# A recommendation network on one Trainium2 core: the first 512 embedding rows put together from upper halves and bytes, and two copies of a stack sent ahead of the other two

## The chip, the cores and the metric

The kernel runs on one core of one Trainium2 chip, and alone on it. A core has five engines with instruction streams of their own: TensorE (PE in the rows; PEld is its loading of weights), VectorE (DVE), ScalarE (ACT), GpSimd (POOL) and SyncE (SP). They meet through semaphores. Sixteen DMA engines move the data. The metric is the device time of one execution in microseconds (us), lower is better.

## The reference

For 2048 samples, each with 24 fields, a row of 32 values is looked up per field. Each of the 276 pairs of fields gives a bilinear product of 32 values, once from the plain rows and once from rows scaled by a small gate network; one long matrix product, two normalised layers and a sigmoid follow.

```
idx = x + OFFSETS[None, :]                 # 24 fields, 1000 rows each
e = emb[idx]                               # (B, 24, 32)
z = e.mean(axis=2)
a = relu(z @ se_w1.T);  A = relu(a @ se_w2.T)
v = e * A[:, :, None]
p(t) = (einsum('bpe,pef->bpf', t[:, I], bl_W) + bl_b) * t[:, J]      # 276 pairs (I, J)
h = bn_relu(concat(p(e), p(v)) @ w1 + b1, g1, be1)
h = bn_relu(h @ w2 + b2, g2, be2)
out = sigmoid(h @ w3 + b3)
```

## The kernel before

The samples are worked in four chunks of 512 (n = 0 to 3). The 24 fields make six blocks J of four fields; a block, transposed, is 128 partitions (four fields by 32 values) by 512 samples, and lies in `EV[.., slot, 0, :]`. The gated copy lies in `EV[.., slot, 1, :]`.

**Main part.** For each field i that stands first in pairs, `build_stack` (L405 to L413) lets SyncE copy four 32-partition pieces into a 128-partition tile `stack`: two times the rounded (high) part of the field's rows, two times the remainder (low). ScalarE makes the high part of a block (`high`, L713), VectorE the low part (`low`, L840). TensorE multiplies the stack by `pairW` (L532), VectorE adds a bias and multiplies by the partner block (L859), TensorE contracts with `mlpW` (L546). There are 69 such groups per chunk. The group with number 10 needs a `swap` (L421), a copy from SBUF to SBUF that SyncE issues behind the first four stacks.

**Rows of the chunks 1 to 3** come by indirect DMAs of GpSimd. **Rows of chunk 0** are picked by TensorE, which is the stage that the change touches. Block by block (`load_table`, L356) the four tables of 1000 rows come to SBUF as 125 partitions by 4 x 8 rows. TensorE spreads the row numbers of a field over 125 partitions (`spread_rows`), ScalarE takes them as fp16 (`take_spread`, L666), VectorE compares them with the row names of step k = 0 to 7 (L810) and gets a 0/1 matrix `hots`; TensorE multiplies table parts by it. So that nothing is lost in bfloat16, a table is cut into three parts: the upper half of each word as it stands, and two remainders by two subtractions on VectorE (`cut_table`, L797 and L799). All three add up in one PSUM bank. ScalarE copies two blocks at a time to EV (`take_rows`, L686).

All loads, from the tables and the weights to the stacks, are issued by SyncE on one queue, in the order of the program: `xs`, table 0, `gate_down`, table 1, the raw pair weights, `up`, tables 2 to 5, `pair_bias`, sixteen copies into `pairW` (L377 wait for `hi_w`, L381 for `lo_w`), two pieces of `mlpW` (L386), four small ones, two stacks, a piece of `mlpW`, a stack, a piece, a stack, the swap, two copies into `mix`, further stacks. `hi_w` is ScalarE's rounding of the raw pair weights (L723), `lo_w` VectorE's remainder (L814).

Of the kernel before, what the change touches and what calls it, by code (L numbers as in the profile page):

```python
# [7 lines left out]
I32 = mybir.dt.int32  # L8
F16 = mybir.dt.float16
BF16 = mybir.dt.bfloat16  # L10
ALU = mybir.AluOpType
ACT = mybir.ActivationFunctionType
# [3 lines left out]
CB = 512  # L16
# [15 lines left out]
HOT_SLOTS = 4  # L32
SPREAD_SLOTS = 2


# [114 lines left out]
def build(nc, x, emb, pair_weights, mlp_weights, biases, down, up, vectors1, vectors2, second, third, out):  # L150
# [62 lines left out]
    with ExitStack() as ctx:  # L213
# [47 lines left out]
        spare_mlp = mlpW[:].rearrange("p g a m -> p (g a m)")[0:VP]  # L261
        spare_ev = EV[:, 6:9, :, :].rearrange("p j s b -> p (j s b)")[0:VP, WP:]
# [3 lines left out]
        rests = [spare_mlp[:, (NB + k) * TABLE:(NB + k + 1) * TABLE] for k in range(PART_SLOTS)]  # L266
        lows_at = (NB + PART_SLOTS) * TABLE
        lows = [spare_mlp[:, lows_at:lows_at + TABLE // 2].bitcast(BF16), spare_ev[:, 0:TABLE // 2].bitcast(BF16)]
        hots = [spare_hl[0:VP, k * HOT // 2:(k + 1) * HOT // 2].bitcast(BF16) for k in range(HOT_SLOTS)]
# [6 lines left out]
        def upper(words):  # L276

            return words.bitcast(BF16).rearrange("p (n two) -> p n two", two=2)[:, :, 1]

        act1 = HL[:, 0, 0, :, :].bitcast(F32)  # L280
# [32 lines left out]
        table_in = [sem(f"table_in{J}") for J in range(NB)]  # L313
        rest_done, parts_ready = sem("rest_done"), sem("parts_ready")
        spread_done, spread_ready = sem("spread_done"), sem("spread_ready")
# [37 lines left out]
        def _(sp):  # L353
# [141 lines left out]
        def _(pe):  # L495
# [9 lines left out]
            def gate_hidden(k, n):  # L505
                pe.wait_ge(en_ready, n * NPAIR + k + 1)
# [52 lines left out]
            def wait_taken(step):  # L559

                n, kind, k = step
                if kind == "group":
                    pe.wait_ge(q_done, n * NG + k + 1)
                elif kind == "rows":
                    pe.wait_ge(en_ready, (n + 1) * NPAIR + k + 1)
                else:
                    pe.wait_ge(vn_ready, (n + 1) * NPAIR + k + 1)

            pe.wait_ge(ident_done, 1)
            pe.wait_ge(x_floated, 1)
# [3 lines left out]

            def spread_rows(u):

                if u:
                    pe.wait_ge(spread_ready, u)  # L580
                for k in range(2):
                    f = 2 * u + k
                    mm = nc.tensor.matmul(Y[2][0:VP, k, :], field_pick[:, f:f + 1].to_broadcast([F, VP]), x_turned,  # L583
                                          start=True, stop=True)
                mm.then_inc(spread_done, 1)

            def pick_rows(J):
                slot = (J // 2) % 2
                pe.wait_ge(parts_ready, J + 1)
                if J == 4:  # L590
                    pe.wait_ge(en_ready, 1)
                parts = (upper(tables[J]), upper(rests[J % PART_SLOTS]), lows[J % PART_SLOTS])
                for k in range(PICK):
                    if k % 4 == 0 and J + 1 < NB:
                        spread_rows(2 * (J + 1) + k // 4)
                    pe.wait_ge(hot_ready, J * PICK + k + 1)
                    for a, part in enumerate(parts):
                        for r in range(FIELDS_PER_BLOCK):
                            at = (r * PICK + k) * E
                            mm = nc.tensor.matmul(Y[slot][r * E:(r + 1) * E, J % 2, :], part[:, at:at + E],  # L600
                                                  hots[(J * PICK + k) % HOT_SLOTS][:, r * CB:(r + 1) * CB],
                                                  start=(k == 0 and a == 0), stop=(k == PICK - 1 and a == len(parts) - 1))
                    mm.then_inc(hot_used, 1)

            pe.wait_ge(pick_ready, 1)
            pe.wait_ge(x_turned_ready, 1)
            spread_rows(0)
            spread_rows(1)
            for k in range(NPAIR):
# [47 lines left out]
        def _(act):  # L657
            act.wait_ge(x_rows_done, 1)
            nc.scalar.copy(x_turned, Y[1][0:F, 0, :]).then_inc(x_turned_ready, 1)

            def take_spread(u):
                J, k = u // 2, u % 2
                act.wait_ge(spread_done, u + 1)
                if J >= SPREAD_SLOTS:
                    act.wait_ge(hot_ready, PICK * (J - SPREAD_SLOTS + 1))
                nc.scalar.copy(spread_x[J % SPREAD_SLOTS][:, k * 2 * CB:(k + 1) * 2 * CB],  # L666
                               Y[2][0:VP].rearrange("p s b -> p (s b)")).then_inc(spread_ready, 1)

            def take_rows(k, slot, n):
                if n == 0:  # L670
                    act.wait_ge(hot_used, 2 * PICK * (k + 1))
                else:
                    act.wait_ge(t_done, (n - 1) * NPAIR + k + 1)
                for J in (2 * k, 2 * k + 1):
# [44 lines left out]

            for J in range(NB):  # L720
                if J == 2:
                    act.wait_ge(w_in, 16)
                    nc.scalar.copy(w_high, w_low).then_inc(hi_w, 1)  # L723
                    act.wait_ge(up_in, 16)
                    nc.scalar.copy(gate_up[:], up_raw).then_inc(hi_up, 1)
                take_spread(2 * J)
                take_spread(2 * J + 1)
                if J == 3:
                    take_rows(0, 0, 0)
                if J == 5:  # L730
                    take_rows(1, 1, 0)
            take_rows(2, 0, 0)
            hidden(0)
# [45 lines left out]
        def _(dve):  # L779
# [10 lines left out]

            def cut_table(J):

                dve.wait_ge(table_in[J], 16)
                if J >= PART_SLOTS:
                    dve.wait_ge(hot_used, PICK * (J - PART_SLOTS + 1))
                table, rest = tables[J], rests[J % PART_SLOTS]
                nc.vector.tensor_tensor(rest, table, upper(table), ALU.subtract).then_inc(rest_done, 1)  # L797
                dve.wait_ge(rest_done, J + 1)
                nc.vector.tensor_tensor(lows[J % PART_SLOTS], rest, upper(rest), ALU.subtract).then_inc(parts_ready, 1)  # L799

            cut_table(0)
            for J in range(NB):
                dve.wait_ge(spread_ready, 2 * (J + 1))
                for k in range(PICK):
                    at = J * PICK + k
                    if k == 4 and J + 1 < NB:
                        cut_table(J + 1)
# [4 lines left out]
                if J == 1:  # L812
                    dve.wait_ge(hi_w, 1)
                    nc.vector.tensor_tensor(w_low.bitcast(F32R), w_low, w_high.bitcast(F32), ALU.subtract).then_inc(lo_w, 1)  # L814
            dve.wait_ge(hi_up, 1)
            for q in (1, 3):
                part = gate_up[q * E:(q + 1) * E, :]
                nc.vector.tensor_tensor(part, up_raw[q * E:(q + 1) * E, :], part.bitcast(F32), ALU.subtract
                                        ).then_inc(up_ready, 1)

            def sum_hidden(n):
# [134 lines left out]
```

## Time and profile before

| | |
|---|---|
| time, median of 3 runs (all) | 552.98 us (551.3 to 553.27) |
| the profiled execution | 554.35 us, span 552.5 us |
| mean granted clock of TensorE | 0.981 |
| busy: TensorE, VectorE, GpSimd, ScalarE | 506.6, 449.4, 287.2, 72.7 us |
| first product of the main part (L532) | begins at 82.55 us |

The span is what the profile covers, from its first to its last instruction; 1.85 us of the profiled execution lie around it. All sums are made against 554.35 us. Three runs differ by 2 us.

### The profile page before, as it was taken

What the parts mean: (1) busy time and instruction counts of PE and PEld (TensorE: products, weight loads), DVE (VectorE), ACT (ScalarE), POOL (GpSimd) and SP (SyncE); (2) the same over time, 40 slices, a digit from 0 to 9 for tenths busy, and PEclk for the clock granted to TensorE, in tenths of its full rate; (3) what the DMA queues carried; (4) which work ended last, traced back from release to release, by engine and by line L of the source; (5) the groups of instructions that cost most, each with busy time, mean ns of one, the idle gap of its engine ahead of it and who ended that gap; (6) DMA issues with size and microseconds to landing.
All of it is one profiled execution on the core that took longest, in us unless ns stands there. A gap on an engine that the chain in (4) does not pass through costs nothing.

```text
span 552.5 us, 6959 instructions
## 1 busy us (share of the span) xinstructions
PE 506.6 (92%) x2510; PEld 214.9 (39%) x2510; DVE 449.4 (81%) x419; ACT 72.7 (13%) x83; POOL 287.2 (52%) x297
## 2 busy tenths in 40 slices
PE   3879629899998989999999899999999999999997
PEld 1223214344443444444434334444434344444443
DVE  4799737778969968879889797878889888899864
ACT  3423310010020001010020012010120200000005
POOL 5787777777777777777777777773000000000000
PEclk9989958999999999999999999999999999999999
DMA  6479989927545694365555855365557761655720
GB/s 147 148 165 207 209 204 241 201 48 181 137 108 118 173 209 123 81 150 120 133 126 132 210 124 148 80 147 131 123 115 166 167 153 42 159 123 134 174 65 1
DMA packets 49295, 77.70 MB, mean 141 GB/s; under 512 B 14514, under 2 KB 22122, under 8 KB 48110
## 3 DMA queue, kind: packets, MB, share of 16 engines
q1 hardware_dynamic: 40046, 72.53, 56.0%
q0 software_dynamic: 9216, 4.74, 4.4%
q8 instruction: 20, 0.33, 0.3%
q14 instruction: 13, 0.11, 0.1%
HBM read 14.30 MB, written 0.01 MB: 26 GB/s over the span
## 4 chain that ended last, share of the span: by engine, by line
PE 74%; DVE 9%; DMA 7%; SPq 6%; ACT 2%; issue 1%; DVEq 0%; ACTq 0%
PE sums L546 42%; PE Y L532 26%; SPq L412 4%; DMA mlpW<-in_emb 3%; DMA EV<-EV 3%; DVE HL L810 3%; DVE Q L859 3%; PE Y L600 1%; PE sums L510 1%; PE Y L501 1%; DMA stack<-HL 1%; PE Y L519 1%; DVE mlpW L797 1%; SPq L366 1%; DVE EV L814 0%
## 5 line engine op out<-in xcount | busy, mean ns | idle before, releaser
L859 DVE SCALAR_TENSOR_TENSOR Q<-Y,pair_bias,EV 128x1024 f32<-128x1024 f32 x264 | 324.6, 1277 | 67.8 <-PE Y L532 41.5
L485 POOL DMA_INDIRECT nat<-in_emb,xs x288 | 285.2, 990 | 87.8 <-issue 86.8
L546 PE MATMUL sums<-Q,mlpW 128*64 128x512 f32 x1104 | 259.0, 601 | 0.0
L532 PE MATMUL Y<-stack,pairW 128*128 128x512 f32 x624 | 177.8, 417 | 19.5 <-issue 10.2
L532 PEld LDWEIGHTS Y<-stack,pairW 128*128 128x128 f32 x624 | 108.9, 190 | 119.8 <-issue 75.5
L546 PEld LDWEIGHTS sums<-Q,mlpW 128*64 128x64 f32 x1104 | 70.4, 136 | 139.4 <-issue 127.2
L713 ACT CAST HL<-EV 128x1024 fp32r<-128x1024 f32 x24 | 25.0, 1046 | 172.6 <-DMA stack<-HL 154.4
L600 PE MATMUL Y<-HL,mlpW 125*32 125x512 bf16 x480 | 35.2, 417 | 6.6 <-DVE HL L810 6.6
L810 DVE TENSOR_SCALAR HL<-Q,H 125x2048 bf16<-125x2048 f16 x48 | 32.7, 749 | 0.0
L686 ACT COPY EV<-Y 128x1024 f32<-128x1024 f32 x12 | 12.2, 1014 | 141.4 <-PE Y L501 108.9
L840 DVE TENSOR_TENSOR HL<-EV,HL 128x1024 fp32r<-128x1024 f32 x24 | 29.2, 1216 | 1.1 <-ACT HL L713 1.1
L600 PEld LDWEIGHTS Y<-HL,mlpW 125*32 125x32 bf16 x480 | 10.8, 103 | 26.8 <-DVE HL L810 18.9
L717 ACT ACTIVATE EV<-sums,vec 64x512 f32<-64x512 f32 x4 | 2.7, 683 | 107.0 <-PE sums L546 107.0
L834 DVE SCALAR_TENSOR_TENSOR EV<-Y,EV 128x1024 f32<-128x1024 f32 x12 | 14.5, 1215 | 2.8 <-PE Y L519 2.8
L666 ACT CAST Q<-Y 125x1024 f16<-125x1024 f32 x12 | 12.1, 1012 | 32.1 <-PE Y L583 32.1
L859 DVE SCALAR_TENSOR_TENSOR Q<-Y,pair_bias,mix 128x1024 f32<-128x1024 f32 x12 | 15.3, 1276 | 1.1 <-PE Y L532 1.1
L519 PE MATMUL Y<-a_stack,gate_up 128*128 128x512 f32 x24 | 9.1, 483 | 6.9 <-DVE a_stack L828 4.9
L797 DVE TENSOR_TENSOR mlpW<-mlpW 125x1024 f32<-125x1024 f32 x6 | 7.3, 1215 | 6.5 <-DMA mlpW<-in_emb 6.5
L510 PE MATMUL sums<-EV,gate_down 128*3 128x512 f32 x48 | 12.3, 592 | 0.3 <-ACT EV L686 0.3
L583 PE MATMUL Y<-H 24*125 24x512 f16 x24 | 9.0, 461 | 3.4 <-DVE mlpW L799 1.6
L600 PE MATMUL Y<-HL,EV 125*32 125x512 bf16 x96 | 9.9, 400 | 0.0
L501 PE MATMUL Y<-ident,nat 128*128 128x128 f32 x72 | 9.6, 276 | 0.3 <-DVE Q L859 0.3
(63 smaller groups left out, 93.3 us busy)
## 6 DMA issues: line engine op xcount, KB each, us to landing
stack<-HL SPq DMA_DIRECT2D x368, 128.0 KB
mix<-EV SPq DMA_DIRECT2D x24, 256.0 KB, 3.8
nat<-in_emb,xs POOLq DMA_INDIRECT x288
mlpW<-in_mlp_weights SPq DMA_DIRECT2D x3, 1088.0 KB, 18.0
EV<-EV SPq DMA_DIRECT2D x24, 128.0 KB, 2.3
mlpW<-in_emb SPq DMA_DIRECT2D x6, 500.0 KB
pairW<-Q SPq DMA_DIRECT2D x8, 320.0 KB, 9.0
pairW<-EV SPq DMA_DIRECT2D x8, 320.0 KB, 14.4
```

The lines of the kernel that those rows point to most:

```text
L412: sp.dma_start(stack[q * E:(q + 1) * E, slot, :, :].bitcast(F32), HL[r * E:(r + 1) * E, I % 2, :, q % 2, :].bitcast(F32)).then_inc(stack_i ...
L485: nc.gpsimd.indirect_dma_start(nat[:, nat_slot(J, n), t, r * E:(r + 1) * E], None, emb, bass.IndirectOffsetOnAxis(ap=xs[:, n * TB + t, f:f ...
L501: mm = nc.tensor.transpose(Y[slot][:, J % 2, t * PARTS:(t + 1) * PARTS], nat[:, nat_slot(J, n), t, :], ident[:])
L510: mm = nc.tensor.matmul(to, gate_down[:, J, :], EV[:, ev_slot(J, n), 0, :], start=(k == 0), stop=(k == NPAIR - 1))
L519: mm = nc.tensor.matmul(Y[slot][:, J % 2, :], gate_up[:, J * PARTS:(J + 1) * PARTS], a_stack[:], start=True, stop=True)
L532: mm = nc.tensor.matmul(Y[slot][:, s, :], pairW[:, tile * PARTS:(tile + 1) * PARTS], stack[:, field_at(i, n)[1], s, :], start=(k == 0), st ...
L546: mm = nc.tensor.matmul(acc(n)[s * M1:(s + 1) * M1, :], mlpW[:, g, s, :], Q[:, where, s, :], start=(g == 0), stop=(g == NG - 1))
L600: mm = nc.tensor.matmul(Y[slot][r * E:(r + 1) * E, J % 2, :], part[:, at:at + E], hots[(J * PICK + k) % HOT_SLOTS][:, r * CB:(r + 1) * CB] ...
L713: nc.scalar.copy(HL[:, J % 2, :, 0, :], EV[:, ev_slot(J, n), :, :]).then_inc(hi_ready, 1)
L810: nc.vector.tensor_scalar(hots[at % HOT_SLOTS], spread_x[J % SPREAD_SLOTS], row_names[:, k:k + 1], None, ALU.is_equal).then_inc(hot_ready, 1)
L840: nc.vector.tensor_tensor(HL[:, J % 2, :, 1, :], EV[:, ev_slot(J, n), :, :], HL[:, J % 2, :, 0, :].bitcast(F32), ALU.subtract).then_inc(lo ...
L859: nc.vector.scalar_tensor_tensor(out=Q[:, at % Q_SLOTS, :, :], in0=Y[slot][:], scalar=pair_bias[:, g:g + 1], in1=second, op0=ALU.add, op1= ...
```

## The change

1. The table's lower 16 bits are no longer made into two float remainders. `cut_table` moves to ScalarE: from each word byte 1 (times 256) and byte 0 (times 1) are written as bfloat16 integers. The upper halves add up in one PSUM bank, the two byte parts in another; ScalarE casts the second to an integer in EV (`take_lower`), VectorE joins both by a bitwise or (`make_whole`).
2. Row numbers are spread and taken field by field (24 pieces of 512) in place of two fields at a time (12 of 1024).
3. VectorE's `lo_w` stands behind the comparisons of block 2, before behind those of block 1. ScalarE's `hi_w` stands behind the cut of table 2, `hi_up` behind that of table 4.
4. `build_stack` waits for the high part first, issues its two copies, and waits for the low part only ahead of the other two.
5. TensorE multiplies zeros ahead of the first stage (`warm_up`, 13 matmuls).

```
-                pe.wait_ge(parts_ready, J + 1)
-                parts = (upper(tables[J]), upper(rests[J % PART_SLOTS]), lows[J % PART_SLOTS])
+                pe.wait_ge(parts_ready, 2 * (J + 1))
+                parts = ((upper_bank, upper(tables[J]), True, True),
+                         (lower_bank, lower[J % PART_SLOTS][:, 0, :], True, False),
+                         (lower_bank, lower[J % PART_SLOTS][:, 1, :], False, True))
...
+            def cut_table(J):
+                act.wait_ge(table_in[J], 16)
+                if J >= PART_SLOTS:
+                    act.wait_ge(hot_used, PICK * (J - PART_SLOTS + 1))
+                for to, (k, worth) in enumerate(((1, 256.0), (0, 1.0))):
+                    nc.scalar.activation(lower[J % PART_SLOTS][:, to, :], byte_of(tables[J], k), ACT.Copy, scale=worth
+                                         ).then_inc(parts_ready, 1)
+            def take_lower(J):
+                act.wait_ge(hot_used, PICK * (J + 1))
+                nc.scalar.copy(EV[:, ev_slot(J, 0), 0, :].bitcast(I32), Y[J % 2][:, 1, :]).then_inc(lower_taken, 1)
...
+            def make_whole(J):
+                dve.wait_ge(lower_taken, J + 1)
+                rows_of = EV[:, ev_slot(J, 0), 0, :].bitcast(I32)
+                done = nc.vector.tensor_tensor(rows_of, Y[J % 2][:, 0, :].bitcast(I32), rows_of, ALU.bitwise_or)
...
-                sp.wait_ge(lo_ready, n * NB + I + 1)
...
-                for q in range(4):
+                sp.wait_ge(hi_ready, n * NB + I + 1)
+                for q in (0, 2, 1, 3):
+                    if q == 1:
+                        sp.wait_ge(lo_ready, n * NB + I + 1)
```

On VectorE, the first stage of the kernel before, blocks 0 to 3: L797 and L799 cut a table, L810 are the comparisons, L814 is `lo_w`.

```order
L797 TENSOR_TENSOR mlpW<-mlpW 125x1024
L799 TENSOR_TENSOR EV<-mlpW 125x1024
L810 TENSOR_SCALAR HL<-Q,H 125x2048 x8
L797 TENSOR_TENSOR mlpW<-mlpW 125x1024
L799 TENSOR_TENSOR mlpW<-mlpW 125x1024
L810 TENSOR_SCALAR HL<-Q,H 125x2048 x4
L814 TENSOR_TENSOR EV<-EV,Q 128x2560
L810 TENSOR_SCALAR HL<-Q,H 125x2048 x4
```

The same stretch of the changed kernel: L842 are the comparisons, L831 is `make_whole`, L846 is `lo_w`.

```order
L842 TENSOR_SCALAR HL<-Q,H 125x2048 x12
L831 TENSOR_TENSOR EV<-Y,EV 128x512
L842 TENSOR_SCALAR HL<-Q,H 125x2048 x8
L831 TENSOR_TENSOR EV<-Y,EV 128x512
L842 TENSOR_SCALAR HL<-Q,H 125x2048 x4
L846 TENSOR_TENSOR EV<-EV,Q 128x2560
L842 TENSOR_SCALAR HL<-Q,H 125x2048 x4
```

Two instructions of 1024 elements per block have left VectorE, one of 512 has come, and `lo_w` has moved behind one block more.

On ScalarE, changed kernel, the blocks 1 to 3: L686 takes spread row numbers, L695 cuts a table, L701 is `take_lower`, L763 is `hi_w`. Before, this stretch held per block two copies of 1024 elements and nothing else but `hi_w`, `hi_up` and `take_rows`.

```order
L695 ACTIVATE mlpW<-mlpW 125x1024 x2
L701 CAST EV<-Y 128x512
L686 CAST Q<-Y 125x512 x4
L695 ACTIVATE mlpW<-mlpW 125x1024 x2
L763 CAST Q<-EV 128x2560
L701 CAST EV<-Y 128x512
L686 CAST Q<-Y 125x512 x4
L695 ACTIVATE mlpW<-mlpW 125x1024 x2
```

Seven instructions per block stand here now, and `hi_w` between the cut of table 2 and the row numbers of block 3.

On SyncE's queue the loads and copies stand in the same order before and after; in the changed kernel the first stack and the second read as follows.

```order
L407 DMA w3s<-in_third 128x4
L419 DMA stack<-HL 32x2x512 [waits hi_ready]
L419 DMA stack<-HL 32x2x512
L419 DMA stack<-HL 32x2x512 [waits lo_ready]
L419 DMA stack<-HL 32x2x512
```

Only the wait for the low part has moved, from the first to the third copy of a stack.

## Rows read from the trace of the kernel before

**Rows 1.** Busy time by stretch: from:to, length, engines, PEclk, DMA share, GB/s.

```profile
18.00:32.00 14.00, 10.90 (x146) 4.04 (x148) 13.17 (x16) 6.10 (x5) 10.95 (x11) 0.88 0.38 128
34.00:70.00 36.00, 27.91 (x403) 9.86 (x396) 31.41 (x42) 10.44 (x13) 27.77 (x28) 0.98 1.03 203
72.00:76.00 4.00, 0.36 (x1) 0.00 (x0) 2.98 (x3) 0.99 (x1) 3.17 (x3) 0.50 0.46 157
104.00:108.00 4.00, 4.00 (x18) 1.54 (x18) 3.30 (x4) 0.00 (x0) 3.08 (x4) 1.00 1.07 222
200.00:300.00 100.00, 98.67 (x422) 42.27 (x418) 85.25 (x73) 12.16 (x14) 76.22 (x79) 1.00 0.54 128
```

**Rows 2.** Chain that ended last, first 110 us: start, us, what.

```profile
8.78 16.18 DMA mlpW<-in_emb
...
54.24 8.23 PE Y L600 x142
...
73.03 1.24 DVE HL L840
74.28 0.70 SPq L412
...
86.47 15.91 DMA EV<-EV
```

**Rows 3.** Timeline 82 to 104.6 us, TensorE and VectorE: start, us, instruction, [idle before].

```profile
82.55 3.73 PE L532 MATMUL Y<-stack,pairW 128*128 128x512 f32 x8 [10.19 <-issue]
...
100.67 1.20 PE L532 MATMUL Y<-stack,pairW 128*128 128x512 f32 x4
103.75 0.73 PE L532 MATMUL Y<-stack,pairW 128*128 128x512 f32 x2 [1.88 <-DVE Q L859]
...
102.41 2.48 DVE L859 SCALAR_TENSOR_TENSOR Q<-Y,pair_bias,EV 128x1024 f32<-128x1024 f32 x2 [3.32 <-DMA EV<-EV]
```

**Rows 4.** Groups by line, first 64 us: busy us, mean ns, idle before.

```profile
L810 DVE TENSOR_SCALAR HL<-Q,H 125x2048 bf16<-125x2048 f16 x48 | 32.7, 749 | 0.0
L666 ACT CAST Q<-Y 125x1024 f16<-125x1024 f32 x12 | 12.1, 1012 | 32.1 <-PE Y L583 32.1
...
L797 DVE TENSOR_TENSOR mlpW<-mlpW 125x1024 f32<-125x1024 f32 x6 | 7.3, 1215 | 6.5 <-DMA mlpW<-in_emb 6.5
...
L814 DVE TENSOR_TENSOR EV<-EV,Q 128x2560 fp32r<-128x2560 f32 x1 | 2.8, 2806 | 0.0
...
L723 ACT CAST Q<-EV 128x2560 fp32r<-128x2560 f32 x1 | 2.3, 2338 | 0.3 <-DMA EV<-in_pair_weights 0.3
```

**Rows 5.** Timeline of the first stage: one spread pair, two steps; two small operations behind.

```profile
22.35 0.64 PE L583 MATMUL Y<-H 24*125 24x512 f16 x2
22.92 0.62 PE L600 MATMUL Y<-HL,mlpW 125*32 125x512 bf16 x8
...
23.58 0.61 PE L600 MATMUL Y<-HL,mlpW 125*32 125x512 bf16 x8
...
64.63 0.57 ACT L694 COPY EV<-sums 3x512 f32<-3x512 f32 x1 [1.13 <-PE sums L510]
65.24 0.69 DVE L823 TENSOR_TENSOR EV<-sums,EV 3x512 f32<-3x512 f32 x1 [1.72 <-ACT EV L694]
```

**Rows 6.** Timeline, SyncE's queue: start, us of issuing, what, count.

```profile
32.71 1.24 SPq L377 DMA_DIRECT2D pairW<-Q  x2
33.99 3.03 SPq L381 DMA_DIRECT2D pairW<-EV  x2
...
62.05 0.43 SPq L402 DMA_DIRECT2D w3s<-in_third  x1
```

**Rows 7.** DMAs issued from 57 to 59 us: count, KB each, median us to landing.

```profile
mlpW<-in_mlp_weights SPq DMA_DIRECT2D x2, 1088.0 KB, 19.6
```

**Rows 8.** SyncE's waits, 280 to 320 us (total, times, longest); TensorE's wait there.

```profile
SPq L412 <- DVE HL L840: 0.3, 1, 0.3
...
313.48 1.16 PE L532 MATMUL Y<-stack,pairW 128*128 128x512 f32 x4 [1.35 <-DMA stack<-HL]
```

More of the change, by code:

```diff
@@ L265, in build @@
         tables = [spare_mlp[:, k * TABLE:(k + 1) * TABLE] for k in range(NB)]
-        rests = [spare_mlp[:, (NB + k) * TABLE:(NB + k + 1) * TABLE] for k in range(PART_SLOTS)]
-        lows_at = (NB + PART_SLOTS) * TABLE
-        lows = [spare_mlp[:, lows_at:lows_at + TABLE // 2].bitcast(BF16), spare_ev[:, 0:TABLE // 2].bitcast(BF16)]
+        lower = [spare_mlp[:, (NB + k) * TABLE:(NB + k + 1) * TABLE].bitcast(BF16).rearrange("p (two n) -> p two n", two=2)
+                 for k in range(PART_SLOTS)]
         hots = [spare_hl[0:VP, k * HOT // 2:(k + 1) * HOT // 2].bitcast(BF16) for k in range(HOT_SLOTS)]
@@ L278, in upper, with byte_of @@
             return words.bitcast(BF16).rearrange("p (n two) -> p n two", two=2)[:, :, 1]
+        def byte_of(words, k):
+            return words.bitcast(U8).rearrange("p (n four) -> p n four", four=4)[:, :, k]
         act1 = HL[:, 0, 0, :, :].bitcast(F32)
@@ L564, in wait_taken, with warm_up @@
                 elif kind == "rows":
-                    pe.wait_ge(en_ready, (n + 1) * NPAIR + k + 1)
+                    pe.wait_ge(en_ready, n * NPAIR + k + 1)
                 else:
                     pe.wait_ge(vn_ready, (n + 1) * NPAIR + k + 1)
+            def warm_up(times):
+                for _ in range(times):
+                    nc.tensor.matmul(Y[0][:, 0, :], a_stack[:, 0:PARTS], a_stack[:], start=True, stop=True)
+            pe.wait_ge(a_clear, 1)
+            warm_up(4)
             pe.wait_ge(ident_done, 1)
@@ L575, in _, with spread_rows @@
             mm.then_inc(x_rows_done, 1)
[L577 to L585, printed above, removed]
-            def pick_rows(J):
-                slot = (J // 2) % 2
-                pe.wait_ge(parts_ready, J + 1)
-                if J == 4:
-                    pe.wait_ge(en_ready, 1)
-                parts = (upper(tables[J]), upper(rests[J % PART_SLOTS]), lows[J % PART_SLOTS])
+            def spread_rows(f):
+                if f >= 2:
+                    pe.wait_ge(spread_ready, f - 1)
+                nc.tensor.matmul(Y[2][0:VP, f % 2, :], field_pick[:, f:f + 1].to_broadcast([F, VP]), x_turned,
+                                 start=True, stop=True).then_inc(spread_done, 1)
@@ L596, in pick_rows @@
                     pe.wait_ge(hot_ready, J * PICK + k + 1)
-                    for a, part in enumerate(parts):
+                    for bank, part, begins, ends in parts:
                         for r in range(FIELDS_PER_BLOCK):
                             at = (r * PICK + k) * E
-                            mm = nc.tensor.matmul(Y[slot][r * E:(r + 1) * E, J % 2, :], part[:, at:at + E],
+                            mm = nc.tensor.matmul(bank[r * E:(r + 1) * E, :], part[:, at:at + E],
                                                   hots[(J * PICK + k) % HOT_SLOTS][:, r * CB:(r + 1) * CB],
-                                                  start=(k == 0 and a == 0), stop=(k == PICK - 1 and a == len(parts) - 1))
+                                                  start=(k == 0 and begins), stop=(k == PICK - 1 and ends))
@@ L603, in pick_rows @@
                     mm.then_inc(hot_used, 1)
+            warm_up(1)
             pe.wait_ge(pick_ready, 1)
             pe.wait_ge(x_turned_ready, 1)
-            spread_rows(0)
-            spread_rows(1)
+            for r in range(FIELDS_PER_BLOCK):
+                spread_rows(r)
+            warm_up(8)
             for k in range(NPAIR):
@@ L718, in move_halves @@
                                      ).then_inc(halves_moved, 1)
-            for J in range(NB):
-                if J == 2:
+            for r in range(FIELDS_PER_BLOCK):
+                take_spread(r)
+            cut_table(0)
+            for J in range(NB - 1):
+                if J:
+                    take_lower(J - 1)
+                for r in range(FIELDS_PER_BLOCK):
+                    take_spread(FIELDS_PER_BLOCK * (J + 1) + r)
+                cut_table(J + 1)
+                if J == 1:
                     act.wait_ge(w_in, 16)
                     nc.scalar.copy(w_high, w_low).then_inc(hi_w, 1)
+                if J == 3:
                     act.wait_ge(up_in, 16)
                     nc.scalar.copy(gate_up[:], up_raw).then_inc(hi_up, 1)
[L726 to L732, printed above, removed]
+            take_lower(NB - 2)
+            take_lower(NB - 1)
             hidden(0)
@@ L789, in _ @@
             dve.wait_ge(names_ready, 1)
[L791 to L801, printed above, removed]
+            def make_whole(J):
+                dve.wait_ge(lower_taken, J + 1)
+                rows_of = EV[:, ev_slot(J, 0), 0, :].bitcast(I32)
+                done = nc.vector.tensor_tensor(rows_of, Y[J % 2][:, 0, :].bitcast(I32), rows_of, ALU.bitwise_or)
+                done.then_inc(row_whole, 1)
             for J in range(NB):
-                dve.wait_ge(spread_ready, 2 * (J + 1))
+                dve.wait_ge(spread_ready, FIELDS_PER_BLOCK * (J + 1))
                 for k in range(PICK):
                     at = J * PICK + k
-                    if k == 4 and J + 1 < NB:
-                        cut_table(J + 1)
+                    if k == 4 and J:
+                        make_whole(J - 1)
                     if at >= HOT_SLOTS:
@@ L819, in _ @@
                                         ).then_inc(up_ready, 1)
+            make_whole(NB - 1)
             def sum_hidden(n):
```

35 lines of the change are left out of this document (20 added, 15 removed).

## The prediction

> **What bounds the kernel now.** I read the table of stretches first, to see which resource is full where; then the chain that ended last, through the first 110 us; then the timeline where that chain ends in a transfer. From 104 us on TensorE is the bound: in 200 to 300 us it is busy for 98.67 of 100 us [rows 1]. So the change, which rebuilds the first stage, is worth what it moves at the point where TensorE starts to run without a break. The chain shows the picking of chunk 0 up to 62.47 us (54.24 + 8.23), then the gates, the low part of block 0 until 74.27 us, and the issue of the first stack at 74.28 us [rows 2]. It looks as if a shorter first stage would shift all that follows. But then the chain enters one transfer for 15.91 us: the swap, issued at 86.47 us, landed near 102.4 us [rows 2], and VectorE had waited for it for 3.32 us, TensorE for VectorE 1.88 us [rows 3]. A copy of 128 KB doesn't take 16 us by itself; it stood in the queue. The DMA engines are full from 34 to 70 us (share 1.03) and full again at 104 to 108 us (1.07) [rows 1]. What decides is how far the queue has come, not when the stacks are issued.
>
> **Some DMA engines are later than others.** From 18 to 32 us nearly nothing but tables is under way, and the DMA share is 0.38 at 128 GB/s: some 6 of 16 engines' worth, gathers included [rows 1]. The tables lie on few engines. These then get their sixteenth of the `pairW` and `mlpW` traffic on top, and are behind by the end of it. The share in 72 to 76 us shows this: 0.46 [rows 1], while the two `mlpW` pieces issued from 57.02 us on land only 19.6 us later in the median [rows 7]. Most engines are done and have nothing (the stacks are not issued yet); the late ones still work off the weights.
>
> The Trainium skill says how many engines a transfer gets (DMA: Bandwidth & Descriptors, section on why a DMA increments its semaphore by 16): the largest number up to 16 that divides the slowest dimension on both sides. By this rule a table of 125 partitions goes over 5 engines. The share of 0.38 agrees. If tables were spread over all sixteen, no engine would be late, and the rival "room in the queue" below would be the forecast.
>
> **The first stage.** Before, a block costs VectorE eight comparisons, 32.7 / 48 x 8 = 5.45 us, and two cuts of 1.22 us: 7.9 us [rows 4]. After, it is 5.45 us and one `make_whole`, which the trace does not show; the nearest is L823, two sources, one in PSUM, 512 elements: 0.69 us [rows 5]. Its bounds are zero and 1.22 us (L797, twice the elements [rows 4]); I take 0.69: 6.1 us. TensorE needs 8 steps of 0.66 us (23.58 - 22.92) and four spreads at half of 0.57 us (22.92 - 22.35): 6.4 us [rows 5]. ScalarE gets four row-number copies and a `take_lower` of 512 elements, near 0.57 us each by L694 [rows 5], at most 1.01 us by L666 [rows 4], and two byte cuts of 1024 elements, near 1.01 us by L666. That is 4.9 us a block, 7.1 us at the upper bound. So TensorE paces it at 6.4 us where VectorE paced it at 7.9 us.
>
> Table 2 lands at 24.96 us (8.78 + 16.18 [rows 2]); the cut makes it 27.0 us. Three blocks at 6.4 us and the last at 6.1 us end at 52.3 us if nothing holds them. Two things do: ScalarE's `hi_w`, 2.34 us [rows 4], now stands ahead of the row numbers of block 3, and VectorE's `lo_w`, 2.8 us [rows 4], ahead of its comparisons; TensorE waits for some 3.2 us in all, at most 5.1 us. I take 55.5 us against 62.47 us; the bounds are 52.3 us and 27.0 + 4 x 7.1 + 5.1 = 60.5 us. Then `make_whole` of the last block waits behind `up`'s two remainders of 768 elements on VectorE, at L797's pace 0.9 us each [rows 4], where before a copy on ScalarE followed at once; this takes 1 us back. Then two copies of each stack wait only for the high part, 1.24 us earlier (L840 [rows 2]). The first stack is issued near 67 us in place of 74.28 us; bounds 63.9 and 72.1 us. SyncE is free by then (its last small load is out at 62.48 us [rows 6]).
>
> The warm-up matmuls lie under the wait for `xs` and for table 0, and cost nothing that later work sees. `lo_w` comes near 36.3 us, and SyncE's third copy into `pairW`, issued at 33.99 us [rows 6], waits for it. The engines that hold the tables have work until then: three tables of 500 KB follow table 2, at 128 GB/s 4.0 us each [rows 1], and the first two copies another 1.9 us (40 KB an engine at the 21.3 GB/s worked out below): until 38.9 us. `lo_w` costs what it exceeds that; with block 2 picked at twice the step it would come near 37.4 us, so I take nothing.
>
> **What becomes of the 7 us.** Whatever the first stage gains within its bounds, the stacks are now issued by 72.1 us, and the time from 72 to 76 us, in which most engines had nothing, is filled with them. The late engines, which carry the last piece of each stack and of the swap too, aren't helped by it: their queue holds the same bytes in the same order. They lose by it. In 72 to 76 us a busy engine moves 157 / (16 x 0.46) = 21.3 GB/s; when all work on stacks, 222 / (16 x 1.07) = 13.0 GB/s [rows 1]. In those 4 us a late engine had moved 85 KB, and will move 52 KB; the missing 33 KB cost 2.5 us at 13.0 GB/s. So the first stack lands up to 2.5 us later than at 82.55 us, and the swap as well, if nothing is given back. Some is: the other engines run out of work earlier ahead of the stacks of block 1, which wait for VectorE, and leave the late ones alone again. I take +1.5 us, between 0 (nobody takes the spare time) and +2.5. A gain is bounded too: group 10's own product ends at 101.87 us (100.67 + 1.20), only 0.54 us ahead of the swap [rows 3], and it hangs on the first stack, which the late engines bring. So at best -0.5 us.
>
> **Later chunks.** The earlier wait in `build_stack` helps where SyncE stands at the low part while TensorE needs the stack. At the one place where TensorE waits for a stack, 1.35 us at 313.48 us, SyncE's wait for VectorE's low part is 0.3 us in all [rows 8]. I take -0.3 us; the bounds are 0 and -1.35 us.
>
> **Sum.** 554.35 + 1.5 - 0.3 = 555.55 us for an execution like the profiled one. This execution is 1.37 us above the median, so 552.98 + 1.2 = 554.2 us. From the bounds alone: -0.5 - 1.35 = -1.85, 551.1 us; +2.5, 555.5 us.
>
> **Rivals.**
> - *Room in the queue.* The stacks land as early as they are issued, and all shifts by 7.2 us: 545.8 us. For it speaks the chain, in which the first stage is a plain sequence; against it the shares of 1.03 and 0.46 and the swap's 15.91 us. Chance 0.08, with 0.05 more for a part of it beyond 0.5%.
> - *The late engines fall behind further (slower).* Nothing is given back, and the eleven others, 4 us ahead, put the mix copies and block 1's stacks into the way too. Another 1.2 us of lost time alone makes +3.7 - 0.3: 556.4 us. It decides from a swap landing at 105.5 us on. For it: each engine gets an even part when all are busy, and the five never get a stretch alone. Chance 0.17.
> - *ScalarE becomes the bound of the first stage (slower).* If a byte cut took 3 us, a block would be 2.9 + 6.0 = 8.9 us, and the stage would end near 27 + 35.6 + 5.1 + 2 = 69.7 us, 7 us late; the stacks would be issued at 80 us and the start lost 3 to 4 us: 556.5 us. It decides from a stack issue after some 77 us. The trace speaks against it: ScalarE's 1.01 us for 1024 elements is less than VectorE's 1.22 us [rows 4]. [...] Chance 0.06.
> - *The spare time isn't taken*, as the stage gets no shorter or SyncE's queue is full: 552.7 us, -0.3 us. Chance 0.10.
>
> **Chances.** The likeliest case has 0.54, and its own range, 551.1 to 555.5 us. A change of 0.5%, 2.8 us, is about what a measurement of this kernel can tell. Faster by more: 0.13 (the first rival and its part). Slower by more: 0.17 + 0.06 = 0.23. The rest, 0.64, is within. The range for 8 in 10 reaches into the slower cases and a little below the bounds: 550.6 to 556.6 us.
>
> **What would show it.** Right: the picking ends near 55.5 us, stacks are issued near 67 us, the DMA share at 72 to 76 us is near 1, yet the first L532 begins at 82.5 to 85 us, and the swap lands at 102 to 105 us. Wrong: the first L532 begins before 81 us (the queue had room), or L695 takes more than 2 us (ScalarE), or the swap lands before 101 us.

## The result, and the profile after

| | before | changed |
|---|---|---|
| median of 20 executions each | 553.05 us (550.83 to 556.19) | 553.59 us (546.12 to 556.82) |
| ratio on record, with 95% interval | | 0.9945 [0.9918, 0.9972] |
| the profiled execution, its span | 554.35 us, 552.5 us | 555.25 us, 553.4 us |

The ratio on record says 0.55% faster, where the prediction had 554.2 us and "within 0.5%". The two medians don't say so: the ratio uses only executions within 1.5% of a kernel's fastest, and one of 546.12 us puts that bound at 554.3 us for the changed kernel, which leaves out its ten slowest and none of the other's. The means over all 20 are 552.92 us for the changed kernel and 553.03 us for the kernel before. In these executions the changed kernel spreads more (standard deviation 3.0 us against 1.5 us). Measured again, below, it is at 0.9988, and has a standard deviation of 1.6 us. Over both measurements it is 0.3 us faster in the mean, with a standard error of 0.5 us: no change that can be told, and not the +1.2 us of the sum. The profile after is of one of its longer executions.

The profile after, first the table of stretches (from:to, length, busy time of PE, PEld, DVE, ACT, POOL, granted clock, DMA share, GB/s), to be read against [rows 1]:

```profile
18.00:32.00 14.00, 12.07 (x176) 4.71 (x172) 11.19 (x18) 9.84 (x14) 10.95 (x11) 1.00 0.40 129
34.00:70.00 36.00, 25.80 (x338) 10.70 (x330) 29.11 (x38) 15.24 (x23) 28.38 (x26) 0.88 1.03 200
72.00:76.00 4.00, 0.00 (x0) 0.00 (x0) 0.00 (x0) 0.00 (x0) 2.84 (x4) 0.50 1.04 240
104.00:108.00 4.00, 4.00 (x19) 1.54 (x18) 3.54 (x3) 0.00 (x0) 3.03 (x4) 1.00 0.70 193
200.00:300.00 100.00, 98.69 (x421) 42.24 (x421) 83.97 (x72) 12.18 (x14) 76.23 (x79) 1.00 0.55 131
```

The hole at 72 to 76 us is filled (0.46 before, 1.04 now). In these 4 us no engine that computes but GpSimd does anything, while the DMA engines are full. The timeline of the changed kernel shows what is waited for (start, length, instruction, idle time before it):

```profile
55.95 1.03 PE L520 MATMUL sums<-EV,gate_down 128*3 128x512 f32 x4
84.91 3.77 PE L542 MATMUL Y<-stack,pairW 128*128 128x512 f32 x8 [18.24 <-issue]
103.05 1.66 PE L542 MATMUL Y<-stack,pairW 128*128 128x512 f32 x6
104.64 2.79 PE L556 MATMUL sums<-Q,mlpW 128*64 128x512 f32 x12
36.27 1.14 SPq L386 DMA_DIRECT2D pairW<-EV  x2
56.33 3.26 SPq L391 DMA_DIRECT2D mlpW<-in_mlp_weights  x2
67.33 7.01 SPq L419 DMA_DIRECT2D stack<-HL  x8
98.99 3.67 DVE L892 SCALAR_TENSOR_TENSOR Q<-Y,pair_bias,EV 128x1024 f32<-128x1024 f32 x3 [1.92 <-PE sums L556]
82.81 1.04 ACT L744 CAST HL<-EV 128x1024 fp32r<-128x1024 f32 x1 [15.51 <-DMA w3s<-in_third]
```

The picking ends at 55.95 us where it ended at 62.47 us, and the first stack is issued at 67.33 us instead of 74.28 us [rows 2]: 7 us are won. The first product begins at 84.91 us instead of 82.55 us [rows 3]: the 7 us are gone, and 2.4 us more. TensorE had then stood idle for 18.24 us, for which the profile names no releaser (`issue`); ScalarE had stood idle for 15.51 us behind a small load (`w3s`) in the same queue. By group 10 the two kernels are level again: the sums begin at 104.64 us, where they began 0.66 us after 103.75 us [rows 3], as VectorE no longer stands for the swap.

What the first stage costs, by groups of lines up to 64 us (busy us, mean ns, idle time before), against [rows 4]:

```profile
L842 DVE TENSOR_SCALAR HL<-Q,H 125x2048 bf16<-125x2048 f16 x48 | 34.1, 764 | 8.2 <-ACT Q L686 4.4 <-PE Y L618 3.1 <-issue 0.4
L695 ACT ACTIVATE mlpW<-mlpW 125x1024 bf16<-125x1024 uint8 x12 | 12.0, 1054 | 1.4 <-DMA mlpW<-in_emb 1.4
L831 DVE TENSOR_TENSOR EV<-Y,EV 128x512 int32<-128x512 int32 x6 | 4.1, 681 | 2.4 <-ACT EV L701 2.4
L846 DVE TENSOR_TENSOR EV<-EV,Q 128x2560 fp32r<-128x2560 f32 x1 | 2.8, 2817 | 0.0
```

A byte cut is 1.05 us, as a word cut on VectorE had been 1.22 us, and `make_whole` 0.68 us. The pieces of `mlpW` issued from 55 to 60 us land later than in [rows 7] (count, KB each, median us to landing):

```profile
mlpW<-in_mlp_weights SPq DMA_DIRECT2D x2, 1088.0 KB, 21.6
```

SyncE's waits from 280 to 320 us, beside [rows 8] (total, times, longest):

```profile
SPq L419 <- PE Y L542: 13.8, 7, 6.8
```

SyncE's wait of 0.3 us for VectorE's low part between 280 and 320 us is gone. TensorE's wait for a stack there is 0.92 us instead of 1.35 us. The prediction took this for the one place of its kind. The same wait stands a chunk earlier, in the kernel before put down to VectorE,

```profile
197.64 1.18 PE L532 MATMUL Y<-stack,pairW 128*128 128x512 f32 x4 [1.63 <-DVE Q L859]
```

and in the changed kernel to the stack:

```profile
198.95 1.16 PE L542 MATMUL Y<-stack,pairW 128*128 128x512 f32 x4 [1.44 <-DMA stack<-HL]
314.37 1.16 PE L542 MATMUL Y<-stack,pairW 128*128 128x512 f32 x4 [0.92 <-DMA stack<-HL]
```

### The profile page after: what moved, and what is told of

Same layout as the page of the kernel before. It is cut to its first block, busy times and chain, and to the rows that moved or that the text cites. A ratio compares the mean times of both kernels' runs of the same rounds, so it can differ in the third digit from the quotient of the medians.

```text
span 553.4 us, 7015 instructions
## 1 busy us (share of the span) xinstructions
PE 510.4 (92%) x2523; PEld 220.3 (40%) x2523; DVE 440.4 (80%) x413; ACT 85.6 (15%) x110; POOL 285.0 (51%) x297
## 4 chain that ended last, share of the span: by engine, by line
PE 75%; issue 3%; DVE 3%; SPq 3%; DMA 2%; ACT 1%; DVEq 0%; ACTq 0%
PE sums L556 43%; PE Y L542 28%; SPq L419 3%; DVE Q L892 2%; DMA stack<-HL 2%; PE Y L508 2%; PE sums L520 1%; PE Y L529 1%; PE Y L667 0%; ACT L804 0%; DVE EV L867 0%; SPq L428 0%; ACT HL L811 0%; ACT HL L800 0%; ACT HL L806 0%
## 5 line engine op out<-in xcount | busy, mean ns | idle before, releaser
L842 DVE TENSOR_SCALAR HL<-Q,H 125x2048 bf16<-125x2048 f16 x48 | 34.1, 764 | 8.2 <-ACT Q L686 4.4
L618 PE MATMUL Y<-HL,mlpW 125*32 125x512 bf16 x576 | 33.9, 380 | 1.1 <-DVE HL L842 1.1
L717 ACT COPY EV<-Y 128x1024 f32<-128x1024 f32 x9 | 9.1, 1013 | 141.1 <-PE Y L508 113.4
L618 PEld LDWEIGHTS Y<-HL,mlpW 125*32 125x32 bf16 x576 | 14.1, 96 | 18.1 <-DVE HL L842 4.0
L686 ACT CAST Q<-Y 125x512 f16<-125x512 f32 x24 | 13.4, 589 | 10.9 <-PE Y L598 10.9
L695 ACT ACTIVATE mlpW<-mlpW 125x1024 bf16<-125x1024 uint8 x12 | 12.0, 1054 | 1.4 <-DMA mlpW<-in_emb 1.4
L529 PEld LDWEIGHTS Y<-a_stack,gate_up 128*128 128x128 f32 x24 | 4.9, 232 | 12.1 <-issue 8.4
```

What stands on the lines that cost most here:

```text
L529: mm = nc.tensor.matmul(Y[slot][:, J % 2, :], gate_up[:, J * PARTS:(J + 1) * PARTS], a_stack[:], start=True, stop=True)
L618: mm = nc.tensor.matmul(bank[r * E:(r + 1) * E, :], part[:, at:at + E], hots[(J * PICK + k) % HOT_SLOTS][:, r * CB:(r + 1) * CB], start=(k ...
```

## The experiments

All were timed over 12 executions (6 for the kernels with even tables), against 23 to 35 of the kernel before on the same chip. Two numbers are given for each: the ratio with its interval, and the mean of all executions against the mean of all 171 executions of the kernel before, on several chips, 553.05 us, with the standard error of that difference.

**The changed kernel again (e1).** No edit.

> The changed kernel once more, unedited, for its spread and for a trace of one of its shorter executions. Its first 20 executions lie between 546.1 and 556.8 us, those of the kernel before between 550.8 and 556.2 us. Theory A (the first product waits for a few late DMA engines, and the early stacks cost them 2.4 us, which the swap gives back): in every execution the first L542 begins at 82.5 to 85 us, and the executions differ behind it; median within 1 us of the kernel before. Theory B (in the shorter executions the late engines are less late): a trace of a short execution shows the first L542 at 78 to 81 us, by as much earlier as the execution is shorter. Theory C (spread alone): both kernels have the same median and no stage of a short execution stands out.

Ratio 0.9988 [0.9963, 1.0013], -0.5 ± 0.5 us; with the first 20 executions -0.3 ± 0.5 us. So there is no difference that can be told. Its profiled execution (551.73 us) looks otherwise at the front. Its timeline:

```profile
67.54 5.85 SPq L419 DMA_DIRECT2D stack<-HL  x8
81.10 4.71 PE L542 MATMUL Y<-stack,pairW 128*128 128x512 f32 x10 [14.22 <-issue]
98.31 1.28 DVE L892 SCALAR_TENSOR_TENSOR Q<-Y,pair_bias,EV 128x1024 f32<-128x1024 f32 x1 [0.67 <-DMA EV<-EV]
```

The stack is issued at the same time, but the first product begins 3.8 us earlier, and the swap is there at 98.3 us. So theory A fell; theory B fits, as this execution is 3.5 us shorter than the one profiled first. The queue varies that much from one execution to the next, and no single profile of the front is to be trusted to 2 us.

**Even tables (e2 in the changed kernel, e3 in the kernel before).** Each table is loaded in two pieces, so that it lies on more DMA engines:

```
+ for some in (slice(0, 112), slice(112, VP)):
+     sp.dma_start(tables[J][some]..., emb[...][some]).then_inc(table_in[J], 16)
```

> The changed kernel, each table loaded by two transfers, 112 partitions and 13, in place of one of 125. Theory A: the tables' 3 MB no longer lie on a few engines, nobody is late, and the queue has room: tables land by some 20 us, the first L542 begins at 70 to 75 us in place of 84.9, and all behind it shifts: 10 to 13 us faster, near 541 us. Rival (the queue is full by its bytes as a whole, not by a few engines): first L542 not before 81 us, within 3 us of the changed kernel.

> The kernel before with the same split of the table loads. Theory A: the first stage is then what the first product waits for, 2 to 4 us shorter as the tables come earlier; stacks issued near 71 us, first L532 near 75 us in place of 82.55, 6 to 8 us faster than the kernel before, and 4 to 6 us slower than the changed kernel with even tables: the first stage's gain, which the queue had swallowed. Rival (bytes as a whole): no change within 3 us, and no difference to the changed kernel with even tables.

Measured: changed 0.9786 [0.9745, 0.9828], -10.8 ± 0.9 us; before 0.9894 [0.9853, 0.9935], -5.2 ± 0.7 us (6 to 8 us expected). The changed kernel with even tables, timeline:

```profile
57.12 3.11 SPq L392 DMA_DIRECT2D mlpW<-in_mlp_weights  x2
67.86 5.43 SPq L420 DMA_DIRECT2D stack<-HL  x8
72.85 3.58 PE L543 MATMUL Y<-stack,pairW 128*128 128x512 f32 x8 [5.65 <-issue]
```

its stretch in which the changed kernel had stood still:

```profile
72.00:76.00 4.00, 3.15 (x7) 2.25 (x8) 1.75 (x2) 0.00 (x0) 3.08 (x4) 0.52 0.88 206
```

its DMAs issued from 56 to 60 us (count, KB each, median us to landing):

```profile
mlpW<-in_mlp_weights SPq DMA_DIRECT2D x2, 1088.0 KB, 9.1
```

and the kernel before with even tables, timeline:

```profile
71.00 5.18 SPq L413 DMA_DIRECT2D stack<-HL  x8
76.14 3.55 PE L533 MATMUL Y<-stack,pairW 128*128 128x512 f32 x8 [7.06 <-issue]
```

The changed kernel issues its first stack as late as without the split (67.86 and 67.33 us), so the picking is no faster; yet the product begins 8 to 12 us earlier. From issue to product it takes 5.0 and 5.1 us with even tables, and without them 17.6 us (the profile after), 13.6 us (e1) and 8.3 us (before). A `mlpW` piece lands after 9.1 us in place of 21.6 us, though it is issued at the same time (57.12 and 56.33 us). The queue behind uneven tables is what swallowed the 7 us. Whether a few late engines hold it up or a backlog of all, these two runs don't separate: even tables also move more in the first 18 us (241 GB/s against 159 GB/s).

By the Trainium skill (DMA: Bandwidth & Descriptors, section on why a DMA increments its semaphore by 16) the split puts 112 partitions on 16 engines and 13 on 13. The traces agree: in the first 18 us the DMA share is 0.95 with the split and 0.67 without.

**The new order of a stack's copies alone, in the kernel before (e4), for the first chunk alone (e6), for the later ones alone (e7).** The edit of e4 is the changed `build_stack`:

```
- sp.wait_ge(lo_ready, n * NB + I + 1)
+ sp.wait_ge(hi_ready, n * NB + I + 1)
- for q in range(4):
+ for q in (0, 2, 1, 3):
+     if q == 1:
+         sp.wait_ge(lo_ready, n * NB + I + 1)
```

> The kernel before with the new build_stack alone (high part first). Theory A: under 0.5 us either way, as the first stack is issued 1.2 us earlier into a queue that is not done, and later stacks wait for slots. Rival (the change's gain in its shorter executions comes from the later chunks' stacks): 2 to 4 us faster, TensorE's waits in 150 to 200 and 260 to 315 us shorter.

> The kernel before with the new order of copies for the first chunk's fields alone. Theory R1 (the reorder gains at the front, where the first copy goes from 74.28 to about 73.1 us and the swap is no longer waited for): ratio about 0.996, 550.6 us, first product about 80.6 us instead of 82.55. Rival R2 (it gains in the later chunks' waits for a stack's copies): ratio 0.999 to 1.000, 552.4 us.

> The kernel before with the new order of copies for all chunks but the first. R1: ratio 0.999 (the waits near 197 and 313 us, 1.63 and 1.35 us in the kernel before, shrink by 0.3 each), about 552.2 us. R2: ratio about 0.996, 550.5 us, with these waits near 0.3 us.

Measured: e4 0.9951 [0.9920, 0.9981], -2.4 ± 0.5 us; e6 0.9966 [0.9932, 1.0000], -1.9 ± 0.7 us; e7 1.0006 [0.9985, 1.0028], -0.4 ± 0.5 us. The reorder gains some 2.4 us, and most of it in the first chunk as far as e6 and e7 tell, which differ by 1.5 ± 0.8 us. The prediction had it in the later chunks, at 0.3 us.

**The changed kernel without the reorder (e5).** The inverse of that edit.

> The changed kernel with the old order of a stack's four copies (wait for the lower half, then 0, 1, 2, 3). Theory A with a mis-sized term (the reorder is worth 2.4 us wherever it stands, the earlier picking costs about 2): ratio about 1.003, 554.7 us. Rival (the reorder gained in the kernel before only because its copies were then the ones waited for; in the changed kernel the copies wait in the queue anyhow): the same as the changed kernel, ratio 0.998 to 1.000, about 552.5 us. In both the first copies are issued about 1 us later than 67.4 us in the changed kernel.

Ratio 1.0051 [1.0021, 1.0081], +2.2 ± 0.8 us. So the rest of the change, taken together, makes the kernel slower; that the earlier picking does it is the likeliest reading, but the parts weren't run one by one. The profiled execution of e5, at 551.0 us its fastest, doesn't show the loss. It shows a front in which the picking came late. Its stretches:

```profile
24.00:32.00 8.00, 5.33 (x70) 2.11 (x66) 3.71 (x6) 4.86 (x6) 6.17 (x7) 0.82 0.40 131
32.00:40.00 8.00, 8.00 (x74) 2.54 (x70) 5.48 (x6) 3.92 (x6) 6.47 (x6) 0.54 0.71 153
```

and its timeline:

```profile
60.47 1.03 PE L518 MATMUL sums<-EV,gate_down 128*3 128x512 f32 x4
73.11 5.36 SPq L417 DMA_DIRECT2D stack<-HL  x8
78.47 5.92 PE L540 MATMUL Y<-stack,pairW 128*128 128x512 f32 x12 [7.28 <-issue]
```

Here TensorE was busy for 5.33 of 8 us from 24 to 32 us, the granted clock was 0.54 from 32 to 40 us (0.5 is the lower level, 1.2 GHz), the picking ended at 60.47 us, and the stacks were issued at 73.11 us. The product then began at 78.47 us, before that of either profile of the changed kernel, which had picked more than 4 us sooner (84.91 and 81.10 us). In this execution picking late cost nothing.

**Order without the earlier wait (e9 before, e10 changed).** All four copies behind the low part, in the order 0, 2, 1, 3.

> The kernel before with a stack's copies in the order 0, 2, 1, 3 but still all behind the lower half. Theory W (the reorder gains because the two copies of the upper half no longer wait for the lower half): ratio 0.999 to 1.001, about 552.7 us. Rival O (the order of the four copies by itself makes the stack land earlier): ratio about 0.995, 550.0 us.

> The changed kernel with the order 0, 2, 1, 3 but all four copies behind the lower half. Theory W: as with the old order, ratio about 1.005, 555 us. Rival O: as the changed kernel, ratio about 0.999, 552.3 us.

Measured: e9 0.9939 [0.9915, 0.9963], -3.0 ± 0.3 us; e10 1.0018 [0.9988, 1.0047], +0.5 ± 0.7 us. Theory W fell: the earlier wait, which the edit seems to be about, isn't needed for the gain. In the kernel before the order is what gains. In the changed kernel e10 lies between, and doesn't decide.

**Four more orders in the kernel before (e13, e14, e17, e18), and the kernel before against itself (e15).** One line each in the four, `for q in (...)`, all behind the low part. Copies 0 and 2 read the high part, 1 and 3 the low; copy q writes partitions 32 q to 32 q + 31 of the stack.

> The kernel before with a stack's copies in the order 0, 3, 2, 1: the sources alternate between upper and lower half as in the old order, only the targets change. Theory S (copies that follow each other gain when they read the same half): no gain, ratio 0.998 to 1.001, 552.7 us. Rival D (they gain when they do not write neighbouring groups of 32 partitions one after the other, here only at the first step): between, ratio 0.996 to 0.998.

> The kernel before with the order 2, 0, 1, 3: the sources stand in pairs as in the new order, with other targets in turn. Theory S: the gain of the order 0, 2, 1, 3, ratio 0.993 to 0.996, 550 us. Rival D (0 and 1 are neighbours): 0.996 to 0.999. If neither, and what was measured was an accident of that call: 0.999 to 1.001.

> The kernel before, without an edit, against itself: what the method shows where nothing differs. Every theory: ratio 0.999 to 1.001, the interval across 1; its profile is a second execution of the kernel before, with the first product between 80 and 83 us.

> The kernel before with a stack's copies in the order 1, 3, 0, 2: no copy writes the group of 32 partitions next to the one before it, and the sources stand in pairs. Theory D (targets that lie apart gain): as the order 0, 2, 1, 3, about 550 us, ratio 0.993 to 0.996. If the gain belongs to the order 0, 2, 1, 3 alone, for a reason not named so far: 0.998 to 1.001, 552 to 553 us.

> The kernel before with the order 1, 0, 3, 2: neighbours follow each other as in the old order, sources alternate. Theory D: no gain, ratio 0.999 to 1.001, 552.8 us. If any order but 0, 1, 2, 3 gains: 0.994 to 0.998.

| order | partitions written: lower half L (0 to 63), upper half U | ratio, 95% | mean, us |
|---|---|---|---|
| 0, 1, 2, 3 (e15, unchanged) | L L U U | 0.9988 [0.9955, 1.0020] | -0.3 ± 0.5 |
| 1, 0, 3, 2 (e18) | L L U U | 1.0004 [0.9979, 1.0028] | 0.0 ± 0.3 |
| 0, 3, 2, 1 (e13) | L U U L | 0.9978 [0.9945, 1.0011] | -1.7 ± 0.7 |
| 2, 0, 1, 3 (e14) | U L L U | 0.9994 [0.9965, 1.0024] | -0.8 ± 0.6 |
| 0, 2, 1, 3 (e9) | L U L U | 0.9939 [0.9915, 0.9963] | -3.0 ± 0.3 |
| 1, 3, 0, 2 (e17) | L U L U | 0.9938 [0.9912, 0.9964] | -3.4 ± 0.4 |

The kernel against itself is level, so 0.6% is real. Theory S (sources in pairs) fell with e14, which has them in pairs and gains nothing that can be told. Theory D as I had put it, by neighbouring groups, doesn't fit well either: 0, 2, 1, 3 and 2, 0, 1, 3 have one neighbouring step each and differ by 2 us. What fits all six is the half: orders in which each copy writes the other half than the one ahead of it gain 3 us, those that write the halves in pairs nothing, and the two mixed ones lie between. This sorting was found after the runs, and the order 0, 3, 1, 2 (halves in turn, sources not in pairs), which would test it, wasn't run. The stretch in which it would act is one where the DMA engines are full. There, 82 to 104 us of the kernel before, of e9, of e17, and of e7, whose first chunk has the old order:

```profile
82.00:104.00 22.00, 18.93 (x73) 9.01 (x74) 14.83 (x13) 2.07 (x3) 16.82 (x18) 0.91 1.04 237
```

```profile
82.00:104.00 22.00, 21.52 (x87) 9.29 (x87) 18.04 (x16) 2.06 (x2) 16.82 (x18) 0.95 1.03 261
```

```profile
82.00:104.00 22.00, 20.64 (x84) 8.60 (x82) 17.61 (x15) 2.06 (x2) 16.82 (x18) 0.94 1.03 257
```

```profile
82.00:104.00 22.00, 21.14 (x88) 9.34 (x88) 18.19 (x16) 2.06 (x2) 16.64 (x18) 0.96 1.04 267
```

At the same share e9 and e17 move 261 and 257 GB/s against 237 GB/s. But e7 with the old order moves 267 GB/s, and e15 and e18, with the halves in pairs, 250 and 254 GB/s in their one profiled execution each. The traces therefore don't show how the order gains; what shows that it does are the times.

The Trainium skill has a rule that sorts the orders (SBUF — State Buffer, section on the DMA port swizzle): partitions 0 to 31 and 0 to 63 reach the same 8 of the 16 ports, 64 to 127 the other 8. The times agree in so far as -3.0 and -3.4 us stand where the halves alternate, and -0.3 and 0.0 us where they come in pairs. The same page of the Trainium skill (section on whether two DMAs can hit both halves) gives only 6% for two concurrent DMAs on the two halves and says that they serialize, which speaks against the ports as the cause; no run here times such a pair by itself.

**Even tables and the reorder in the kernel before (e8).**

> The kernel before with each table loaded as 112 and 13 partitions and the new order of copies. If the reorder's gain does not depend on the late DMA engines: 548.4 less 2.4, about 546.0 us, ratio 0.985. If it was gained only through the place of the copies in the late engines' queue: as with even tables alone, ratio 0.989, 548.4 us. In both cases slower than the changed kernel with even tables (0.979), whose picking ends earlier, by 3 us or more.

Ratio 0.9858 [0.9817, 0.9899], -8.2 ± 1.1 us: the two gains add up (-5.2 and -2.4). The changed kernel with even tables is 2.6 ± 1.4 us below it: with an even queue the rest of the change seems to pay (not quite two standard errors), where with an uneven one it cost 2.2 us.

**The second piece of `mlpW` behind the first stack (e11), the same with even tables (e12), and with three quarters of that piece left out (e16).** In e11 and e12 one line goes behind `build_stack(users[0], 0)`; in e16 the piece is loaded for 32 partitions only:

```
  load_mlp_late(0)
- load_mlp_late(1)
  ...
  build_stack(users[0], 0)
+ load_mlp_late(1)
```

> The changed kernel with the second piece of mlpW (1088 KB) issued behind the first stack's copies instead of ahead of them. Theory A (the first stack lands when the late DMA engines have done what was queued ahead of it): 1088 KB less, at the 200 to 220 GB/s of the stretch 34 to 70 us about 5 us less to wait; first product at 76 to 79 us instead of 81 to 85, ratio 0.991 to 0.995, 548 to 550 us. Rival (the first stack is held by something else, or the bytes put behind it hold the next stacks for as long): first product at 81 to 85 us or the loss given back by 104 us, ratio 0.998 to 1.001, 552 us.

> The same move in the changed kernel with even tables. Theory A: there the first stack already lands 4.9 us after its issue, so little is left to gain: ratio 0.977 to 0.980, 540 to 543 us, first product at 72 to 73 us. Rival (the bytes ahead cost in any case): first product at 69 to 70 us, ratio about 0.973, 538 us.

> The changed kernel with 96 of the 128 partitions of the second piece of mlpW left out (816 of 1088 KB are not moved, and what the lookups left stands in their place, so part of the second quarter of the first layer's weights is not the reference's). Theory A in its stronger form (from 34 to about 104 us the DMA engines are what is waited for, and moving a piece only changes who waits): 816 KB at 215 to 225 GB/s are 3.7 us; first product at 77 to 80 us, ratio 0.992 to 0.995. Rival (the front is held by waits between engines and a piece more or less is hidden): 0.997 to 1.000, 551.5 to 552.7 us.

Measured: e11 0.9978 [0.9955, 1.0002], -1.0 ± 0.6 us; e12 0.9858 [0.9829, 0.9887], -7.7 ± 0.6 us; e16 0.9942 [0.9906, 0.9977], -2.7 ± 1.0 us. The timeline of e11:

```profile
67.94 2.63 SPq L418 DMA_DIRECT2D stack<-HL  x4
77.93 4.84 PE L542 MATMUL Y<-stack,pairW 128*128 128x512 f32 x10 [10.64 <-issue]
84.98 0.70 PE L542 MATMUL Y<-stack,pairW 128*128 128x512 f32 x2 [2.21 <-DVE Q L892]
85.62 4.49 PE L556 MATMUL sums<-Q,mlpW 128*64 128x512 f32 x12
102.82 2.80 PE L556 MATMUL sums<-Q,mlpW 128*64 128x512 f32 x12
```

and of e16:

```profile
75.32 4.93 PE L543 MATMUL Y<-stack,pairW 128*128 128x512 f32 x10 [7.68 <-issue]
95.16 2.80 PE L557 MATMUL sums<-Q,mlpW 128*64 128x512 f32 x12
```

In e11, with the piece behind it, the first stack lands where theory A put it (77.93 us). What is gained is given back: the sixth group, the first that reads the second stack, begins only after TensorE has stood still for 2.21 us, and its next twelve products take 4.49 us instead of 2.8 us, as the granted clock is at 0.50 from 86 to 89 us. Group 10's sums begin at 102.82 us, between e1's (100.80 us) and the first profile's (104.64 us). With the bytes gone instead of moved, e16 is 2.4 ± 1.1 us below the changed kernel's mean (3.7 expected). Its profile is of its fastest execution (544.31 us, where the mean is 550.33 us), so the 95.16 us for group 10's sums isn't typical. That the bytes count between 34 and 104 us, and not where one piece of `mlpW` stands among them, fits both runs; but they differ by 1.8 ± 1.1 us only. In e12 the move costs 3.2 ± 1.1 us, where I had expected nothing: the first product begins at 70.73 us, then TensorE stands still for 3.68 us, and the granted clock is 0.57 from 79 to 85 us. With even tables, too, the bytes put behind are waited for.

No version beats the changed kernel with even tables: 542.21 us in the mean, 2% below both kernels.

## Why the prediction was wrong, by its own steps

- **Picking ends near 55.5 us: right.** 55.95 us in the profile after; `make_whole` 0.68 us (0.69 taken), the byte cut 1.05 us (1.01), third copy into `pairW` at 36.27 us (36.3). "ScalarE becomes the bound" fell with the 1.05 us.
- **Stacks issued near 67 us, share at 72 to 76 us near 1: right.** 67.33 us, 1.04.
- **The 7 us are lost in the queue: right**, and now shown by an intervention (e2, e3) and not only argued. "Room in the queue" fell: neither profile of the changed kernel has its first product ahead of 81 us.
- **First product 82.5 to 85 us: right in the profile after** (84.91 us) and in e10 (84.20 us), not in e1 (81.10 us). Four profiles with the old front (before, e7, e15, e18) have it at 79.88 to 82.55 us, so on the whole it comes later and not earlier, with an overlap.
- **The price at the front, +1.5 us (0 to +2.5): right in size by e5**, which has everything but the reorder: +2.2 ± 0.8 us. That it is paid by late engines that lose time to the stacks isn't shown.
- **The swap lands at 102 to 105 us: wrong.** In e1 it is there at 98.3 us, which the prediction had named as a sign against itself, and the profile after has no wait for it.
- **Later chunks, -0.3 us (0 to -1.35): the term that failed.** In the kernel before, the reorder is worth -2.4 ± 0.5 us (e4; -2.9 ± 0.3 us over e4, e9 and e17), beyond the bound of -1.35 us. That bound was read from [rows 8], taken for TensorE's one wait for a stack in a later chunk, which a second one near 197 us contradicts (1.63 us). Even so the later chunks' part was sized well (e7: -0.4 ± 0.5 us); but the same edit also acts in the first chunk (e6: -1.9 ± 0.7 us), where I priced it only as an earlier issue, which the queue swallows. I read the edit as the removal of a wait, and the list of the change says the same, that only the wait has moved. The copies' order has moved too. e9 shows that the order alone gains, and the six orders together suggest that what counts is which half of the partitions successive copies write.
- **The sum.** 32 executions of the changed kernel show -0.3 ± 0.5 us against +1.2 us forecast. With e5's +2.2 us for the rest of the change, some -2.5 us are left for the reorder, which is what e4, e9 and e17 measure by themselves. That one term, forecast at -0.3 us, takes away the whole loss that was forecast.

Open stays why the first 20 executions of the changed kernel spread by 11 us (the 12 of e1 by 6 us), and whether the ports are the cause behind the halves; the runs show the order's effect, not the ports.

## What to carry to other kernels

When the DMA engines are full ahead of the wait that ends last, a faster stage in front of them is worth nothing: look for transfers on few engines (here a share of 0.38 while little but tables loads) and spread those first, as 112 + 13 partitions did for 1 to 2%. Read an edit for everything it alters: a reordered loop over DMAs changes which partitions successive transfers write, and here that was worth more than the wait it removed. A gain that comes from pushing a transfer back is only real if its bytes aren't waited for later in the same full stretch.

## What the runs showed of the hardware

- Loads of 125 partitions keep the DMA share at 0.38 to 0.40 (128 to 129 GB/s) while little but they and the gathers runs, and still delay full-width transfers issued some 30 us later: a 1088 KB piece takes 19.6 and 17.6 us to land in two executions of the kernel before and 17.0 and 21.6 us in two of the changed kernel, 9.1 us in the changed kernel with even tables.
- With four copies of 128 KB into the four quarters of the partitions, the kernel is faster in the two orders L U L U that were run than in L L U U: by 0.6%, with no other difference in e9 and e17.
- One and the same kernel: its first product began at 82.55 us in one execution and at 80.02 us in another, with the stacks issued at 74.28 us in both (the kernel before and e15).
